# Second attention of a gated two-layer block: half-row scores, output bias on TensorE, and another order of three engines

## What was changed

TensorE: a score product contracts the 64 rows in which its key block can be non-zero, and products of the two halves alternate between the banks `pE[0]` and `pE[1]`; the maxima are turned in two transposes to the four query groups side by side, copied to both row halves, and added by products of 64 rows and 256 columns. The output bias enters the output product as its first product (rows of 1/64 times the bias, in a high and a low part), and GpSimd's additions go. In the order, the query projection is split in two around the key and value projections and the first scores, the output product is split into 3, 3 and 6 products, and the maxima are turned ahead of the context. ScalarE copies y of both sequences at the end of the iteration, and the keys ahead of the exponentials. VectorE adds to x and takes statistics one iteration later (so its loop has one more), and takes the row maxima last. The preparation of the next stage's one-hot codes is spread over iterations 1 to 3 (before: 2 and 3).

```diff
-        gbo = sb("gbo", [P, D])
+        share, bo_parts = sb("share", [P, P], F32R), sb("bo_parts", [P, D], F32R)
-        nmaxT = sb("nmaxT", [P, P], F32R)
-        sel = sb("sel", [P, BPT, 2, KP, P], F32R)
+        nmaxT = sb("nmaxT", [P, G, S], F32R)
+        sel = sb("sel", [P, BPT, KP, P], F32R)
...
 # GpSimd
-                    pool.tensor_tensor(xt, xt, gbo[:, :], ALU.add).then_inc(biased, 1)
...
 # TensorE
-            def scores(t, a, b, kh):
-                n = 4 * t + 2 * b + kh
+            def scores(t, a, b):
                 if not (isinstance(t, int) and t == 0 and b == 0):
-                    pe.wait_ge(exped, n - 1)
+                    pe.wait_ge(exped, 4 * t + 2 * b)
                 for j in range(2):
-                    kp = 2 * kh + j
-                    pe.matmul(pE[kh][:, j, :], KB[:, a, b, kp, :, :].rearrange("p e s -> p (e s)"),
-                              QT[:, a, b, :, :].rearrange("p g s -> p (g s)"), start=True, stop=False,
-                              skip_group_check=True)
-                    for gp in range(2):
-                        mm = pe.matmul(pE[kh][:, j, gp * 2 * S:(gp + 1) * 2 * S], sel[:, b, gp, kp, :], nmaxT[:, :],
-                                       start=False, stop=(gp == 1), skip_group_check=True)
-                mm.then_inc(keyed, 1)
+                    for kh in range(2):
+                        rows = slice(64 * kh, 64 * kh + 64)
+                        pe.matmul(pE[kh][:, j, :], KB[rows, a, b, 2 * kh + j, :, :].rearrange("p e s -> p (e s)"),
+                                  QT[rows, a, b, :, :].rearrange("p g s -> p (g s)"), start=(j == 0), stop=False,
+                                  skip_group_check=True)
+                for j in range(2):
+                    for kh in range(2):
+                        rows = slice(64 * kh, 64 * kh + 64)
+                        mm = pe.matmul(pE[kh][:, j, :], sel[rows, b, 2 * kh + j, :], nmaxT[rows, :, :].rearrange("p g s -> p (g s)"),
+                                       start=False, stop=True, skip_group_check=True)
+                        if j == 1:
+                            mm.then_inc(keyed, 1)
...
+            def project_out(t, first, last):
+                terms = [(g, y, w) for g in range(G) for y, w in ((yh, woh), (yh, wol), (yl, woh))]
+                if first == 0:
+                    pe.matmul(pC[:, :, :].rearrange("p a b -> p (a b)"), share[:, :], bo_parts[:, :], start=True, stop=False)
...
 # TensorE's body, the new order alone (waits cut)
+    transposes of xn;  two transposes of nmax;  transposes of ctx (wait: added)
+    project_q((0, 1));  keys and values;  scores(it - 1, o, 0)
+    project_q((2, 3));  weigh(it - 1, o, 0, 0);  weigh(it - 1, o, 0, 1);  scores(it - 1, o, 1)
+    (wait: y_low)  project_out(it - 2, 0, 3);  row_scores(it, 0, 0);  row_scores(it, 0, 1)
+    project_out(it - 2, 3, 6);  weigh(it - 1, o, 1, 0);  weigh(it - 1, o, 1, 1)
+    row_scores(it, 1, 0);  row_scores(it, 1, 1);  project_out(it - 2, 6, 12)
 # ScalarE's body, the new order
+    cT;  KT;  exp(b=0) twice;  QT;  yh;  exp(b=1) twice;  copy_y(it - 1, 0);  copy_y(it - 1, 1)
 # VectorE's body, the new order
+    x += gate * out of tile it - 3;  xT;  nmaxT twice;  statistics of tile it - 3
+    reciprocal;  VB;  KB;  yT;  KR;  QR;  yl;  normalize(it + 1);  four row maxima
-            over_tiles(dve, body, 0, 2)
+            over_tiles(dve, body, 0, 3)
```

More of the change, by code:

```diff
@@ L1116, in second_attention @@
         E = sb("E", [P, 2, 2, G * S])
-        nmax = sb("nmax", [P, BPT, 2, NKV])
-        nmaxT = sb("nmaxT", [P, P], F32R)
-        sel = sb("sel", [P, BPT, 2, KP, P], F32R)
+        nmax = sb("nmax", [P, 2, BPT, NKV])
+        nmaxT = sb("nmaxT", [P, G, S], F32R)
+        sel = sb("sel", [P, BPT, KP, P], F32R)
         den, rec, yraw = (sb(n, [P, BPT, G, S]) for n in ("den", "rec", "yraw"))
@@ L1131, in second_attention @@
         pY = pb("pY", [P, BPT, 2, G, S])
-        vector_set, zeroed, gbo_ready = sem("vector_set"), sem("zeroed"), sem("gbo_ready")
-        xn_ready, biased = sem("xn_ready"), sem("biased")
+        vector_set, zeroed, bias_split = sem("vector_set"), sem("zeroed"), sem("bias_split")
+        xn_ready = sem("xn_ready")
         x_turned, turned, xT_copied, cT_copied = sem("x_turned"), sem("turned"), sem("xT_copied"), sem("cT_copied")
@@ L1158, in _ @@
             next_weights.number(pool)
[L1159 to L1164, removed]
-                    pool.tensor_tensor(xt, xt, gbo[:, :], ALU.add).then_inc(biased, 1)
-            over_tiles(pool, body, 0, 0)
         @block.tensor
@@ L1196, in weigh, with project_q @@
                 mm.then_inc(weighed, 1)
+            def project_q(gs):
+                for g in gs:
+                    for k in range(KD):
+                        mm = pe.matmul(pX[:, g, :], wq[:, k, g, :], xT[:, k, :], start=(k == 0), stop=(k == KD - 1))
+                return mm
             def row_scores(it, b, gp):
@@ L1200, in row_scores @@
                           KR[:, b, :, :, :].rearrange("p k e s -> p (k e s)"), start=True, stop=True).then_inc(scored, 1)
+            def project_out(t, first, last):
+                terms = [(g, y, w) for g in range(G) for y, w in ((yh, woh), (yh, wol), (yl, woh))]
+                if first == 0:
+                    pe.matmul(pC[:, :, :].rearrange("p a b -> p (a b)"), share[:, :], bo_parts[:, :], start=True, stop=False)
+                for n in range(first, last):
+                    g, y, w = terms[n]
+                    mm = pe.matmul(pC[:, :, :].rearrange("p a b -> p (a b)"), y[:, g, :, :].rearrange("p b s -> p (b s)"),
+                                   w[:, g, :], start=False, stop=(n == len(terms) - 1))
+                if last == len(terms):
+                    mm.then_inc(out_done, 1)
             def body(it, a, live, past):
@@ L1210, in body @@
                     mm.then_inc(x_turned, 1)
+                if live(-1):
+                    if not past(-1, 1):
+                        pe.wait_ge(vector_set, 5)
+                    pe.wait_ge(maxed, 4 * it)
+                    for gp in range(2):
+                        mm = pe.transpose(pM[0][0:BPT * NKV, 2 * gp:2 * gp + 2, :].rearrange("p a b -> p (a b)"),
+                                          nmax[:, gp, :, :].rearrange("p b h -> p (b h)"), sh.ident[:, :])
+                    mm.then_inc(max_turned, 1)
+                if live(0):
                     pe.wait_ge(ctx_loaded[a], 16 * (it - a) + 32)
@@ L1219, in body @@
                     mm.then_inc(turned, 1)
[L1220 to L1226, removed]
+                    pe.wait_ge(xT_copied, it + 1)
+                    if not past(0, 1):
+                        pe.wait_ge(wq_sorted, KD)
+                    project_q((0, 1))
                     pe.wait_ge(cT_copied, it + 1)
@@ L1234, in body @@
                     pe.wait_ge(max_copied, it)
-                    scores(it - 1, o, 0, 0)
-                    scores(it - 1, o, 0, 1)
+                    scores(it - 1, o, 0)
+                if live(0):
+                    project_q((2, 3)).then_inc(q_done, 1)
+                if live(-1):
                     weigh(it - 1, o, 0, 0)
-                    scores(it - 1, o, 1, 0)
                     weigh(it - 1, o, 0, 1)
[L1240 to L1250, removed]
+                    scores(it - 1, o, 1)
                 if live(-2):
@@ L1253, in body @@
                         pe.wait_ge(wo_split, 1)
+                        pe.wait_ge(bias_split, 3)
                     pe.wait_ge(y_low, it - 1)
@@ L1257, in body @@
                         pe.wait_ge(k_copied, it + 1)
[L1258 to L1272, removed]
+                    project_out(it - 2, 0, 3)
+                if live(0):
+                    pe.wait_ge(k_rounded, it + 1)
+                    pe.wait_ge(q_rounded, it + 1)
+                    if past(0, 1):
+                        pe.wait_ge(max_copied, it)
+                    row_scores(it, 0, 0)
+                    row_scores(it, 0, 1)
+                if live(-2):
+                    project_out(it - 2, 3, 6)
                 if live(-1):
+                    weigh(it - 1, o, 1, 0)
                     weigh(it - 1, o, 1, 1)
@@ L1278, in body @@
                         row_scores(it, 1, gp)
+                if live(-2):
+                    project_out(it - 2, 6, 12)
             over_tiles(pe, body, 0, 2)
@@ L1307, in body @@
                     act.activation(cT[:, :, :], pC[:, :, :], ACT.Copy).then_inc(cT_copied, 1)
-                if live(-2):
-                    copy_y(it - 2, 1)
+                    act.wait_ge(kv_done, it + 1)
+                    if past(0, 1):
+                        act.wait_ge(k_spread, it)
+                    act.activation(KT[:, :, :].rearrange("p b s -> p (b s)"), pC[:, 0, :], ACT.Identity, bias=bk[:, :]).then_inc(k_copied, 1)
                 if live(-1):
@@ L1313, in body @@
                 if live(0):
[L1314 to L1317, removed]
```

(65 more changed lines are left out.)

## What the kernel has to compute

```python
Q = query @ Wq + bq                     # 32 query heads of 16, in groups of 4
K = key @ Wk + bk                       # 8 key/value heads of 16
V = value @ Wv + bv
scores = einsum('bhgqd,bhkd->bhgqk', Q, K) * scale
w = softmax(scores, axis=-1)
y = einsum('bhgqk,bhkd->bhgqd', w, V)
return y.reshape(B, S, EMBED) @ Wo + bo
# outside: x = x + tanh(g_xattn[1]) * attention(layernorm(x), ctx_4096, ctx_4096, ...)
```

## The kernel as it stood

| what | us |
|---|---|
| time, median of 3 runs (lowest, highest) | 989.51 (989.08, 994.64) |
| profiled execution: its time, its span | 990.93, 989.2 |
| busy over the span: TensorE, its weight loads | 851.5 (86%), 634.9 (64%) |
| busy over the span: VectorE, ScalarE, GpSimd | 722.6 (73%), 595.3 (60%), 155.4 (16%) |
| second attention: first instruction, last weighing of the last tile | 547.6, about 869 |
| one tile in its steady part (the reciprocal starts at 691.48 and at 710.57) | 19.09 |
| of VectorE in a tile: reciprocal, four row maxima, spread keys | 3.35, 2.75, 1.71 |

### Profiler output for the unedited kernel

One profiled execution on the slowest core, in us unless ns is written; L12 is line 12 of the kernel. 1 busy time (PEld: TensorE's weight loads), 2 busy tenths in 40 slices (PEclk: granted clock), 3 DMA queues, 4 the chain that ended last, 5 costly groups with the idle time before them and its releaser, 6 DMA issues. The chain is left out here.

```text
span 989.2 us, 17937 instructions
## 1 busy us (share of the span) xinstructions
PE 851.5 (86%) x6500; PEld 634.9 (64%) x6500; DVE 722.6 (73%) x1351; ACT 595.3 (60%) x1145; POOL 155.4 (16%) x153
## 2 busy tenths in 40 slices
PE   1468999999999981899997698899999999959995
PEld 0256776666676660455554577777777787748984
DVE  6557677787777787689997658767777777736577
ACT  0965787887878866688885344455465555544300
POOL 5014234224224331000000300000010010000000
PEclk9859999999999996899999799999999999987599
DMA  8600000000000000500000600000000000000013
GB/s 309 227 12 12 23 13 12 21 11 11 12 20 11 1 2 0 118 14 1 0 0 1 137 12 12 11 12 21 11 11 21 11 11 2 1 0 1 1 43 127
DMA packets 20142, 31.44 MB, mean 32 GB/s; under 512 B 5184, under 2 KB 6336, under 8 KB 20096
## 3 DMA queue, kind: packets, MB, share of 16 engines
q1 hardware_dynamic: 19600, 30.76, 10.4%
q10 hardware_dynamic: 336, 0.07, 0.0%
q0 software_dynamic: 160, 0.00, 0.0%
HBM read 26.63 MB, written 4.19 MB: 31 GB/s over the span
## 5 line engine op out<-in xcount | busy, mean ns | idle before, releaser
L678 DVE TENSOR_REDUCE a_nmax<-a_pM 128x8 fp32r<-128x384 f32 x128 | 70.2, 549 | 74.4 <-PE a_pM L501 72.0
L499 PE MATMUL a_pM<-a_KM,a_QD 128*128 128x192 f32 x512 | 115.7, 349 | 1.7 <-PEq L89 1.1
L480 POOL TENSOR_TENSOR a_VM<-a_vT,ones 32x544 f32<-32x544 f32 x64 | 87.1, 1362 | 181.1 <-DVE a_vT L717 177.5
L524 PEld LDWEIGHTS a_pY<-a_ET,a_VM 128*64 128x64 f32 x2176 | 72.7, 138 | 47.7 <-issue 39.0
L499 PEld LDWEIGHTS a_pM<-a_KM,a_QD 128*128 128x128 f32 x512 | 83.7, 192 | 15.7 <-issue 9.5
L1179 PE MATMUL a_pE<-a_QT,a_KB 128*128 128x256 f32 x256 | 85.1, 415 | 5.3 <-DVE a_nmaxT L1368 5.3
L575 ACT ACTIVATE a_E<-a_pM 128x384 f32<-128x384 f32 x128 | 62.7, 491 | 44.3 <-PE a_pM L508 43.2
L524 PE MATMUL a_pY<-a_ET,a_VM 128*64 128x48 f32 (+2 forms) x2176 | 85.5, 225 | 0.6 <-ACT a_yraw L600 0.6
L686 DVE STREAM_TRANSPOSE a_ET<-a_E 128x1024 f32<-128x1024 f32 x64 | 78.2, 1223 | 0.0
L1372 DVE RECIPROCAL a_rec<-a_den 128x512 f32<-128x512 f32 x16 | 53.6, 3350 | 28.4 <-ACT a_den L1301 28.4
L1183 PE MATMUL a_pE<-a_nmaxT,a_sel 128*128 128x128 f32 x256 | 68.7, 351 | 0.0
(11 more groups left out here) (309 smaller groups left out, 1905.9 us busy)
## 6 DMA issues: line engine op xcount, KB each, us to landing
a_ctx<-in_ctx SPq DMA_DIRECT2D x32, 256.0 KB
x<-in_x SPq DMA_DIRECT2D x4, 1024.0 KB, 9.3
out<-x SPq DMA_DIRECT2D x16, 256.0 KB, 2.0
w_raw_down<-in_L_ffn_w_down SPq DMA_DIRECT2D x4, 688.0 KB, 13.8
w_raw_gate<-in_L_ffn_w_gate SPq DMA_DIRECT2D x1, 2560.0 KB, 18.7
w_raw_up<-in_L_ffn_w_up SPq DMA_DIRECT2D x1, 2560.0 KB, 17.1
f0w<-in_L_ffn_codes SPq DMA_DIRECT2D x4, 512.0 KB, 8.9
a_wq_in<-in_L_xattn_Wq SPq DMA_DIRECT2D x1, 1024.0 KB, 5.6
```

Source lines behind the costliest of these rows:

```text
L480: pool.tensor_tensor(VM[rows, a, :, :, 0, n, :], vT[rows, :, :, :], ones, ALU.mult).then_inc(spread, 1)
L499: pe.matmul(p[:, i, :, :], QD[:, a, t, :, :].rearrange("p n t -> p (n t)"), KM[:, a, :, TB * t:TB * t + W0], start=(i == 0), stop=False, s ...
L524: mm = pe.matmul(pY[a][r // 2][rows, lo:hi], VM[:, a, j, r, :, :, :].rearrange("p e n d -> p (e n d)"), ET[:, r, at:at + hi - lo], start=( ...
L678: dve.tensor_reduce(nmax[:, m, :], pM[m % NBM][:, :, :, :].rearrange("p i r c -> p (i r) c"), AX.X, ALU.max, negate=True).then_inc(maxed, 1)
```

## Measured

The kernel now needs 3.9% less time.

The changed kernel takes 955.22 us (median of 4 runs, 953.28 to 955.83) against 990.09 us before, measured beside it: a ratio of 0.961, 95% interval 0.958 to 0.9639.

The account below looks back on a forecast made before the run. TensorE was taken to bound the second attention: 18.7 us of work a tile falls to 16.5, plus 0.7 of waits, about 17.2, 1.9 less; over 16 tiles 30 us, giving 959 us, 8 times in 10 between 942 and 978.

Parts of the forecast that it names:

- Overlapping halves: Second attention's score products on alternating row halves overlap: scores 1.0 us, keys 0.3 a sequence; 2.6 us a tile, 2.7 less.
- TensorE's sum: In a second-attention tile, TensorE's work falls from 18.7 to about 16.5 us, additions included; waits 0.7 us, so about 17.2.
- All on the path: The second attention's whole saving, 1.9 us a tile and 30 us over 16 tiles, shortens the kernel's time.
- Sixteen tiles: The second attention saves 1.9 us on each of 16 tiles, 30 us in all.
- The other side: Row halves run one after the other: keys save 0.9 us, new waits cost 1.2 a tile; 1001 us; slower: 0.07.

## Review

### Why the prediction was right

**Main cause.** The stage got faster because two limits of nearly equal length were cut at once: TensorE's own order, 19.09 us a tile, and a loop of about 18.7 us that runs through three engines. TensorE's work fell from 18.7 to 16.1 us a tile by overlapping score products of different row halves and by wider key products; and the loop, which leads from a tile's first transpose over ScalarE's copies of y, VectorE's reciprocal and low part of y to TensorE's output products and the next tile, fell by the new engine order and by the end of GpSimd's addition. Either alone is worth little: the new order and the bias on TensorE, with scores of the old cost, took 986.7 us (ratio 0.993), the half-row scores in the old order 1006.6 us (1.014, slower), both together 955.2 us (0.961).

**Overlapping halves: right in the sum.** The prediction took the overlap of score products on different halves of the rows from the weighing products, which overlap on halves of the columns: 1.0 us for the scores of a sequence and 0.3 for its keys. The trace shows 0.75 and 0.54, the same sum of 1.3. With all four score products on one half of the rows they take 1.62 us, as with all 128 rows, and the kernel 983.7 us. The Trainium skill (TensorEngine Tiling (Array Packing), Key Properties) says that tiles of the array run independently; the 1.62 against 0.75 us agrees.

**TensorE's sum: right, a little too high.** 16.5 us of work and 0.7 us of waits were forecast; 38.78 of 40 us busy on tiles of 16.57 us is 16.1 us and 0.5 us. Not counted was that two weighings behind one another take 1.01 us and not twice 0.58.

**"All on the path": this step failed.** The prediction saw that a tile of before was full of TensorE work and took the whole 1.9 us for the critical path; it booked the new order as a cost (new waits) and GpSimd's addition as of no weight for the end, since VectorE had time to spare by sum. With the half-row scores put alone into the old order, the kernel took 1.4% more: TensorE waited 2.95 us a tile for the low part, and its granted clock fell to 0.50 behind that wait, which cost about 1.6 us a tile. Even a tile there whose clock stayed at 1.00 took 19.14 us, so nothing of the saving came through; by the loop's 18.7 us at most 0.4 of the 2.7 us could have, and that order spends them on a weighing that it moves behind the wait (0.44 us). With the bias taken from GpSimd to TensorE in that old order, 1.5% came back (992.9 us). The time came out right in part by luck, because the change also moved the order; the reason that the prediction gave for it was half of the cause. The loop could be read before: VectorE's reciprocal had waited 2.1 us for the copies of y, in a tile in which TensorE itself waited for only 0.3 us.

**Sixteen tiles: mis-sized, and two errors partly cancel.** The forecast counted 1.9 us on each of sixteen tiles, 30 us. A steady tile lost 2.52 us, not 1.9; times 16 that is 40 us. The stage lost 37.0: its start is 1.5 us longer up to the first reciprocal and its end 0.5 us, and 15 intervals between reciprocals lost 39.0. In iteration 1 VectorE now prepares the next stage's weights ahead of the next tile's copy of x, for which the query projection waits; TensorE stands 4.5 us there, and the granted clock is 0.66 from 590 to 600 us.

**The other side: named, and mis-sized.** The forecast for row halves that run one after the other was 1001 us, from a loss of 1.2 us a tile in new waits; with every product on one half the kernel took 983.7 us, faster than before. The slow side that exists is another: the same scores without the new order.

### What to carry to other kernels

An engine that is busy 98% of a tile need not be the only limit: follow the tile's other loop from engine to engine and add it up, and if it is almost as long (18.7 of 19.09 us here), a cut in the engine's work is worth next to nothing until that loop is cut too. A wait of another engine inside the loop (2.1 us for the copies of y here) gives it away. A short gap of the full engine doesn't: the 0.39 us in front of the output products were named after the low part, and stand behind each weighing. Work taken from TensorE in front of a fixed wait can cost time, since the clock can fall behind the wait that it opens (about 1.6 us a tile here).

### What the hardware showed that was not expected

- Overlap of row halves needs no taking turns: with two products of one half and then two of the other the four take 0.75 us, as they do in turn (955.4 us against 955.2). The Trainium skill (TensorE: Matmul & The Clock Gate, The mechanism) has the matmuls start and end strictly in program order. By that only a middle pair would overlap, an estimate of 3 x 0.40 = 1.2 us from the 0.40 of a product; this run shows 0.75, with the first products of both halves starting together, and the measurement decides, provided that the compiled program keeps the kernel's order, which the records can't show.
- The fp32r key products of 256 columns didn't gain from halves: 0.54 us for four on two halves (up to the next weight load, with the change back to 128 rows in it), 0.57 over 128 rows, 0.77 on one half. The same key work as products of 128 columns takes 0.99 us.
- With the half-row scores and the bias on TensorE in the old order, the granted clock fell to half after a wait of 1.9 us in some tiles and stayed at full after the same wait in others, 18.3 against 19.9 us a tile.
